# Expert up product in 16-bit pairs with the weights stationary

## The diff under test

The up product has the weights as the stationary operand (128 columns of them at a time) and 128 rows moving, so its result stands in PSUM with the hidden units on partitions. The copy out and the four transposes of it are gone, and ReLU reads PSUM directly. Rows (times 2^10) and weights (times a power of two for each expert) are held as pairs of 16-bit floats. The power comes from sums of absolute weights, which are taken in the feed-forward part with 4-bit rounding: eight loads of 512 KB, eight sums on ScalarE, a store and a load of the sums, six operations on VectorE. ReLU takes the inverse scale as its scale operand. Splits of weights are made in two operations where the up and down halves differ in type.

```diff
-        xeT_hi = sb("xeT_hi", [P, 2, KD, P], F32R, moe)
-        xeT_lo = sb("xeT_lo", [P, 2, KD, P], F32R, moe)
+        xeT_hi = sb("xeT_hi", [P, 2, KD, P], F16, moe)
+        xeT_lo = sb("xeT_lo", [P, 2, KD, P], F16, moe)
...
+        w1_e = eh_w[:, :, 0:KD].bitcast(F16).rearrange("p e k (a n) -> p e k a n", a=2)
...
+            for e in range(EXPERTS):
+                sp.wait_ge(w1_seen, e)
+                sp.dma_start(w1_raw[:, :].rearrange("p (k n) -> p k n", k=KD), I["L1_ffn_W1"][e].rearrange("(k p) n -> p k n", p=P)).then_inc(ld["w1"], 16)
+            sp.wait_ge(w1_seen, EXPERTS)
+            sp.dma_start(tops, w1_top[:, :]).then_inc(ld["w1"], 16)
+            sp.wait_ge(ld["w1"], W1_LOADS + 16 * EXPERTS + 16)
+            sp.dma_start(w1_raw[:, :], tops.rearrange("(a p) e -> a (p e)", a=1).broadcast_to([P, P * EXPERTS])).then_inc(ld["w1"], 16)
...
+            def w1_scales():
+
+                dve.wait_ge(ld["w1"], W1_LOADS + 16 * (EXPERTS + 2))
+                ch.link(dve.tensor_reduce(w1_top[:, :], w1_raw[:, :].rearrange("p (r e) -> p e r", e=EXPERTS), AX.X, ALU.max))
+                ch.link(dve.tensor_scalar(w1_top[:, :], w1_top[:, :], W_LEAST, None, ALU.max))
+                ch.link(dve.tensor_scalar(w1_top[:, :].bitcast(I32), w1_top[:, :].bitcast(I32), EXPONENT, None, ALU.bitwise_and))
+                ch.link(dve.tensor_scalar(w1_up[:, :].bitcast(I32), w1_top[:, :].bitcast(I32), EXPONENT, None, ALU.bitwise_xor))
+                ch.done(dve.tensor_scalar(w1_down[:, :], w1_top[:, :], 1.0 / (W_TOP * X_UP), None, ALU.mult))
+                dve.tensor_scalar(w1_up[:, :], w1_up[:, :], W_TOP / 2, None, ALU.mult).then_inc(w1_seen, 1)
...
+                if t == SCALED_AT:
+                    w1_scales()
...
             def weights_low(e):
                 dve.wait_ge(mo["hi"], EARLY_E * PIECES + e - EARLY_E + 1)
-                dve.tensor_tensor(el_w[:, e], two_parts(el_w[:, e]), two_parts(eh_w[:, e]), ALU.subtract).then_inc(mo["weights"], 1)
+                dve.scalar_tensor_tensor(out=w1_e[:, e, :, 1], in0=two_parts(el_w[:, e, 0:KD]), scalar=w1_up[:, e:e + 1],
+                                         in1=w1_e[:, e, :, 0], op0=ALU.mult, op1=ALU.subtract)
+                dve.tensor_tensor(el_w[:, e, KD:], two_parts(el_w[:, e, KD:]), two_parts(eh_w[:, e, KD:]), ALU.subtract).then_inc(mo["weights"], 1)
...
+                        if piece < KD:
+                            raw_w = two_parts(el_w[:, e, piece])
+                            for dst in (w1_e[:, e, piece, 0], raw_w):
+                                ins = act.activation(dst, raw_w, ACT.Copy, scale=w1_up[:, e:e + 1])
...
+            def w1_sum(e):
+
+                act.wait_ge(ld["w1"], W1_LOADS + 16 * (e + 1))
+                act.activation(w1_raw[:, :], w1_raw[:, :], ACT.Abs, accum_out=w1_top[:, e:e + 1]).then_inc(w1_seen, 1)
...
-            def h_out(j):
-                act.wait_ge(mo["up"], j + 1)
-                if j >= 2:
-                    act.wait_ge(mo["ht"], j - 1)
-                act.activation(eh[:, j % 2], ps[:, j % 2], ACT.Copy).then_inc(mo["h"], 1)
...
                 for f in range(FH):
-                    ins = act.activation(ehid[:, j % 2, f], ps[:, 2 + j % 2, f * P:(f + 1) * P], ACT.Relu, bias=eb1_now[:, j % 2, f:f + 1])
+                    ins = act.activation(ehid[:, j % 2, f], ps[:, j % 2, f * P:(f + 1) * P], ACT.Relu, bias=eb1_now[:, j % 2, f:f + 1],
+                                         scale=eb1_now[:, j % 2, FH:])
...
-            for j in range(SLOTS + 1):
-                if j < SLOTS:
-                    bias_of(j)
-                    h_out(j)
-                if j >= 1:
-                    relu_t(j - 1)
+            for j in range(SLOTS):
+                bias_of(j)
                 if j + 2 < SLOTS:
                     x_high(j + 2)
+                relu_t(j)
...
-            def up_w(w, e, k):
-                return w[:, bass.ds(e, 1), k].rearrange("p a n -> p (a n)")
+            def up_w(e, k, part, f):
+                return w1_e[:, bass.ds(e, 1), k, part, f * P:(f + 1) * P].rearrange("p a n -> p (a n)")
...
-                    pe.wait_ge(mo["h"], j - 1)
-                for k in range(KD):
-                    ins = three(ps[:, j % 2], xeT_hi[:, j % 2, k], xeT_lo[:, j % 2, k], up_w(eh_w, e, k), up_w(el_w, e, k), k == 0, k == KD - 1)
-                ins.then_inc(mo["up"], 1)
-
-            def h_transpose(j):
-                pe.wait_ge(mo["h"], j + 1)
-                if j >= 2:
                     pe.wait_ge(mo["relu"], j - 1)
                 for f in range(FH):
-                    ins = pe.transpose(ps[:, 2 + j % 2, f * P:(f + 1) * P], eh[:, j % 2, f * P:(f + 1) * P], ident[:, :])
-                ins.then_inc(mo["ht"], 1)
+                    for k in range(KD):
+                        ins = three(ps[:, j % 2, f * P:(f + 1) * P], up_w(e, k, 0, f), up_w(e, k, 1, f),
+                                    xeT_hi[:, j % 2, k], xeT_lo[:, j % 2, k], k == 0, k == KD - 1)
+                ins.then_inc(mo["up"], 1)
```

More of the change, by code:

```diff
@@ L71 @@
 CREDIT = 4
+W1_LOADS = 32
+FIRST_SUM = 2
+SCALED_AT = 12
+X_UP = 2.0 ** 10
+W_TOP = 2.0 ** 14
+W_LEAST = 2.0 ** -100
+EXPONENT = 0x7F800000
 FIRST_ROWS = 4
@@ L291, in build @@
         assert ffn.at <= at_wq
+        w1_raw = Region(RAW_AT + 14336).put("w1_raw", [P, KD * HID], F32)
+        scales = Region(RAW_AT + 12 * W4)
+        w1_top = scales.put("w1_top", [P, EXPERTS], F32)
+        w1_up = scales.put("w1_up", [P, EXPERTS], F32)
+        w1_down = scales.put("w1_down", [P, EXPERTS], F32)
+        assert scales.at <= 229376
         moe = ExitStack()
@@ L296, in build @@
         rT = sb("rT", [P, RB, KD, P], F32, moe)
-        xeT_hi = sb("xeT_hi", [P, 2, KD, P], F32R, moe)
-        xeT_lo = sb("xeT_lo", [P, 2, KD, P], F32R, moe)
-        eb1 = sb("eb1", [P, EXPERTS, FH], F32, moe)
+        xeT_hi = sb("xeT_hi", [P, 2, KD, P], F16, moe)
+        xeT_lo = sb("xeT_lo", [P, 2, KD, P], F16, moe)
+        eb1 = sb("eb1", [P, EXPERTS, FH + 1], F32, moe)
         src_row = sb("src_row", [P, SLOTS], I32, moe)
@@ L313, in build @@
         at_row = sb("at_row", [P, TOPK, TILES], F32, moe)
-        beyond_att = sb("beyond_att", [P, ATT_REST], F32, moe)
+        beyond_att = sb("beyond_att", [P, ATT_REST + 504], F32, moe)
         el_w = sb("el_w", [P, EXPERTS, KD + FH // 2, HID], F32R, moe)
@@ L331, in build @@
         xin = rn[:, YRING:YRING + RING]
-        eb1_now = sb("eb1_now", [P, 2, FH], F32, moe)
-        eh = sb("eh", [P, 2, HID], F32, moe)
+        eb1_now = sb("eb1_now", [P, 2, FH + 1], F32, moe)
         ehid = sb("ehid", [P, 2, FH, P], F32, moe)
@@ L339, in build @@
         moe.close()
+        w1_e = eh_w[:, :, 0:KD].bitcast(F16).rearrange("p e k (a n) -> p e k a n", a=2)
+        tops = nc.dram_tensor("tops", [P, EXPERTS], F32).ap()
         x_rows = nc.dram_tensor("x_rows", [TOK, D], F32).ap()
@@ L356, in build @@
         kp = sems("kp", "k_ready k_used kT_ready v_ready b_ready b_used v3_ready c_ready c_used zero spread table cast rest")
-        tanh_ready = sem("tanh_ready")
+        tanh_ready, w1_seen = sem("tanh_ready"), sem("w1_seen")
         ATT_NAMES = ("xn xt xhi xlo q qhi qlo scores shifted exp hi lo pt pev pv norm ot othi otlo wo res")
@@ L375, in build @@
         rt = sems("r", "const xn xt full logit logits_out gates prob both rank spread picked rows meta")
-        mo = sems("e", "hi weights xt xhi xlo up h ht bias relu split down y acc")
+        mo = sems("e", "hi weights xt xhi xlo up bias relu split down y acc")
         block = ctx.enter_context(nc.Block())
@@ L474, in _ @@
             barrier(sp, 2)
+            sp.wait_ge(fw["wt"], W_TILES)
+            for e in range(EXPERTS):
[5 more added lines that the diff above has]
+            sp.dma_start(w1_raw[:, :], tops.rearrange("(a p) e -> a (p e)", a=1).broadcast_to([P, P * EXPERTS])).then_inc(ld["w1"], 16)
             barrier(sp, 3)
@@ L486, in _ @@
             sp.dma_start(rank[:, :], I["c_rank"]).then_inc(ld["rank"], 16)
-            sp.dma_start(eb1[:, :, :], I["L1_ffn_b1_cols"].rearrange("p (e f) -> p e f", f=FH)).then_inc(ld["eb"], 16)
+            sp.dma_start(eb1[:, :, 0:FH], I["L1_ffn_b1_cols"].rearrange("p (e f) -> p e f", f=FH)).then_inc(ld["eb"], 16)
             for e in range(EARLY_E, EXPERTS):
@@ L955, in x_low @@
                 src = ps[:, 6 + j % 2, 0:D].rearrange("p (k n) -> p k n", k=KD)
-                dve.tensor_tensor(xeT_lo[:, j % 2], src, two_parts(xeT_hi[:, j % 2]), ALU.subtract).then_inc(mo["xlo"], 1)
+                dve.scalar_tensor_tensor(out=xeT_lo[:, j % 2], in0=src, scalar=X_UP, in1=xeT_hi[:, j % 2],
+                                         op0=ALU.mult, op1=ALU.subtract).then_inc(mo["xlo"], 1)
             def h_split(j):
@@ L1074, in both_halves @@
                         pool.wait_ge(mo["hi"], t - 3)
```

(41 more changed lines are left out.)

## The computation

```python
raw_gate = softmax(einsum('btd,de->bte', x, gate))          # 8 experts
topk_scores, topk_idx = top_k(raw_gate, 2)                  # 2 for each row
h = relu(einsum('btd,edh->beth', x, W1) + b1[None, :, None, :])   # W1: 8 x 256 x 512
expert_out = einsum('beth,ehd->betd', h, W2) + b2[None, :, None, :]
out = einsum('bte,betd->btd', gate_topk, expert_out)
```

## The kernel as it stood

| | before |
|---|---|
| time of the profiled execution / its span | 693.36 us / 691.6 us |
| TensorE matmul busy, whole span | 588.2 us (85%) |
| VectorE / ScalarE / GpSimd busy | 506.4 / 355.2 / 309.6 us |
| 555 to 660 us (experts): TensorE, VectorE, ScalarE, GpSimd busy of 105 us | 105.0, 54.0, 60.6, 56.5 us |
| granted TensorE clock, 555 to 660 us | 1.00 of 2.4 GHz |
| second attention (330 to 500 us, 170 us): TensorE, VectorE, ScalarE busy | 149.1, 122.3, 87.6 us |

### Profiler output for the unedited kernel

One profiled execution on the slowest core, in us unless ns is written; L12 is line 12 of the kernel. 1 busy time (PEld: TensorE's weight loads), 2 busy tenths in 40 slices (PEclk: granted clock), 3 DMA queues, 4 the chain that ended last, 5 costly groups with the idle time before them and its releaser, 6 DMA issues.

```text
span 691.6 us, 15496 instructions
## 1 busy us (share of the span) xinstructions
PE 588.2 (85%) x5569; PEld 527.4 (76%) x5569; DVE 506.4 (73%) x1061; ACT 355.2 (51%) x905; POOL 309.6 (45%) x308
## 2 busy tenths in 40 slices
PE   6569999899898999999857999987918999999940
PEld 4258999779897888888747999975915999999940
DVE  6668898769958999998835888885595555555537
ACT  3636676646746445544325777661223555555520
POOL 3847777848721000000013788894404555555420
PEclk9569999999999999999977999997557999999985
DMA  8060000000000000000005000000931222222229
GB/s 230 19 193 2 2 2 3 2 1 1 1 1 1 1 0 1 1 1 1 1 6 178 2 2 3 2 3 5 373 111 53 64 77 78 78 77 77 64 89 313
DMA packets 27731, 36.69 MB, mean 53 GB/s; under 512 B 4156, under 2 KB 22397, under 8 KB 27530
## 3 DMA queue, kind: packets, MB, share of 16 engines
q1 hardware_dynamic: 23914, 25.48, 11.6%
q0 software_dynamic: 3744, 10.23, 4.8%
HBM read 26.39 MB, written 9.31 MB: 52 GB/s over the span
## 4 chain that ended last, share of the span: by engine, by line
PE 57%; DVE 25%; POOL 5%; issue 5%; ACT 4%; DMA 2%; SPq 1%; POOLq 1%; DVEq 0%; ACTq 0%
PE ps L1508 13%; PE ps L1509 12%; PE ps L1510 12%; PE ps L1623 5%; PE ps L1608 5%; PE ps L1944 2%; DVE fhs L732 2%; DVE fh L788 2%; DVE x_sb L989 2%; PE ps L1886 2%; DVE fha L748 2%; DVE fh L749 1%; DVE fha L747 1%; PE ps L1630 1%; PE ps L1921 1%
## 5 line engine op out<-in xcount | busy, mean ns | idle before, releaser
L1061 POOL TENSOR_TENSOR p_lo<-prob,p_hi 128x616 f16<-128x616 f32 x64 | 87.3, 1364 | 4.0
L1024 POOL TENSOR_TENSOR rstd<-mv,eps_col 128x4 f32<-128x4 f32 (+3 forms) x11 | 2.2, 201 | 171.1 <-DVE mv L530 171.1
L1055 POOL CAST p_hi<-prob 128x616 f16<-128x616 f32 x64 | 44.7, 698 | 44.4 <-ACT prob L1241 44.3
L1150 POOL DMA_INDIRECT y_rows<-rn,dst_row x39 | 38.7, 992 | 55.8 <-DVE rn L970 55.8
L519 DVE CAST ehT_hi<-ehid 128x512 fp32r<-128x512 f32 x39 | 16.7, 428 | 61.6 <-ACT ehid L1485 61.6
L1241 ACT ACTIVATE prob<-prob 128x616 f32<-128x616 f32 x64 | 45.9, 718 | 27.4 <-DVE prob L643 27.4
L1249 ACT ACTIVATE pT<-ps 128x512 f32<-128x512 f32 (+1 forms) x96 | 46.7, 522 | 24.5 <-PE ps L1608 24.4
L643 DVE TENSOR_TENSOR prob<-ps,smax 128x308 f32<-128x308 f32 x128 | 55.2, 473 | 2.2
L1146 POOL DMA_INDIRECT rn<-x_rows,src_row x39 | 39.9, 1022 | 36.3 <-DVE dst_row L935 24.7
L1471 ACT ACTIVATE eh<-ps 128x512 f32<-128x512 f32 x39 | 23.3, 597 | 55.8 <-PE ps L1510 55.8
L638 DVE TENSOR_REDUCE smax<-ps 128x8 f32<-128x616 f32 x64 | 50.4, 788 | 0.7 <-PE ps L1510 0.7
(11 more groups left out here) (303 smaller groups left out, 2047.4 us busy)
## 6 DMA issues: line engine op xcount, KB each, us to landing
el_w<-in_L_ffn_W_dram SPq DMA_DIRECT2D x16, 512.0 KB, 7.8
eh_w<-y_rows SPq DMA_DIRECT2D x16, 256.0 KB, 5.8
x_sb<-in_x_dram SPq DMA_DIRECT2D x4, 512.0 KB, 8.0
x_rows<-rn SPq DMA_DIRECT2D x4, 512.0 KB, 9.9
out_dram<-x_sb SPq DMA_DIRECT2D x16, 128.0 KB, 3.5
stage<-in_L_xattn_W_dram SPq DMA_DIRECT2D x2, 512.0 KB, 4.2
eb<-in_L_ffn_b_dram SPq DMA_DIRECT2D x1, 1024.0 KB, 9.9
w<-in_L_ffn_w_down_dram SPq DMA_DIRECT2D x1, 704.0 KB, 9.6
```

Of the source, the lines that this page charges most:

```text
L1055: pool.tensor_copy(p_hi[:, t % 2, c], prob[:, t % 2, c]).then_inc(s["hi"], 1)
L1061: pool.tensor_tensor(p_lo[:, t % 2, c], prob[:, t % 2, c], p_hi[:, t % 2, c], ALU.subtract).then_inc(s["lo"], 1)
```

## Timing with the edit

Change in run time: +5.0%.

The changed kernel takes 725.93 us (median, 724.37 to 728.27) against 691.43 us before. The ratio is 1.0501, with a 95% interval from 1.0475 to 1.0526: slower by 5%. The profiled execution took 724.97 us, its span is 722.9 us.

The account below looks back on a forecast made before the run. TensorE was taken to set the time in the experts' stage. 691.3 - 18.7 (slots) - 1 (last slot) + 2.2 (scales) + 1 (attention copies, weight splits) = 674.8 us; predicted 675 us, between 669 and 691 us.

Parts of the forecast that it names:

- the sum of a slot: Experts' stage, TensorE: up product 1.35 us, transposes of a later slot's rows 0.13, down product 1.51, together 2.99 us.
- saves 0.48 us in each of 39 slots, 18.7 us: Experts' stage: each slot falls from 3.47 to 2.99 us, which takes 18.7 us off the kernel.
- The other side: Up product: 24 matmuls at run-time weight addresses might cost 0.09 us each, slot 3.80 us, kernel about 706 us; slower: chance 0.13.
- The operations on the scales: Feed-forward part: six operations on nearly full VectorE should show in the time, adding about 2.2 us.
- second attention and routing: Doubled copies in the second attention and split weight operations before routing were put at 1 us added.
- The last up product to the last result: Last slot: the copy and the transposes leave the chain, saving about 1 us.
- The eight sums on ScalarE: Feed-forward part: the sums fall into ScalarE's idle half, with no time added.
- they should keep up with 2.99 us: Experts' stage: engines other than TensorE lose work and should keep pace with a slot of 2.99 us.

## Review

### Why the prediction was wrong

**Main cause.** The change replaces 6 up matmuls of a slot by 24, and with them 2 fused and 2 plain register operations, which compute weight addresses from the expert's number, by 16 fused ones. TensorE's sequencer, which hands the array its instructions, needs 0.124 us from one such fused operation to the next, and 0.645 us for loading and checking the next expert's number. Its steps add up to 4.0 us in a slot, and it has no gap of over 0.25 us in the 4.24 us that the slot takes, while the array would need 2.99 us; before, the array's 3.47 us covered the sequencer's work, with 0.85 us to spare. The median slot went from 3.47 to 4.24 us, and from the first to the last transposes of expert rows it took 27.6 us longer, of 31.3 us by which the spans differ. With the up weights at build-time addresses the changed kernel took 679.55 us (slot 2.99 us) instead of 725.93 us, and with addresses computed once and still read from registers 679.42 us. In the kernel before, three added loads of the number in a slot, with no work added to the array, brought 734.43 us (one run) for 691.46 us.

**The step that failed** is the sum of a slot: "1.35 + 0.13 + 1.51 = 2.99 us". All its terms are times of the array. As such they were right to the hundredth: with build-time addresses the 24 matmuls took 1.35 us and the slot 2.99 us. What was missing is the sequencer's own sum as a second bound beside the array's: it was put at nothing, and it filled 4.24 us. So "saves 0.48 us in each of 39 slots, 18.7 us" became 0.77 us lost in each, about 30 us. The rows for it stood in the trace of before: its queue instructions, 7 fused register operations, 7 plain ones and a load in each slot, one register operation every 0.12 us within a product. I read the matmul rows alone.

The Trainium skill, page TensorE: Matmul & The Clock Gate, section Back-to-back issue gap, gives two figures for 128 columns: about 56 ns by its formula for the gap of a single matmul, and about 81 ns as the sustained pace of load and matmul pairs. The trace with build-time addresses shows 0.056 us through 24 pairs with a new 16-bit tile in two of three, so here the formula's figure holds and the 81 ns do not. The page's 81 ns would have given 1.94 us for the up product, an estimate.

**The other side.** The prediction named run-time addresses as the way to a slower kernel, with 0.09 us for each of 24 matmuls, 706 us and a chance of 0.13. The direction and the suspect were right, the mechanism and size were not: addresses read from registers ran at 0.056 us. The cost lies with computing them, it took the up product itself only to about 1.75 us, and it brought a second part that a price per matmul doesn't show: the sequencer's lead was used up by the end of the up product, so that the load of the number stood open with 0.55 us of idle array in each slot. Moving that load behind the down product changed nothing (725.01 us), because the two parts are one sum.

**The other terms.** The operations on the scales were put at 2.2 us; VectorE took 2.94 us for them, since the reduction over 1024 strided elements alone took 2.15 us. They lay on its path as said: from VectorE's first to its last product of hidden rows that stage took 133.5 to 133.6 us in the six traces with the new preparation and 131.3 us in the two without, 2.2 us longer. That the growth comes to the 2.2 us of the term is in part luck: no row of before had priced the operations, and they took more. For second attention and routing 1 us was set; from there to the first expert rows it took 183.4 to 184.0 us for 181.3 and 181.5 us, 1.9 to 2.7 us longer. The last up product to the last result took 6.8 us for 7.5 us, a gain of 0.7 us where 1 us was set. The eight sums on ScalarE (1.06 us each) did fall into its idle time. With the orientation alone put back (rows stationary again, the 16-bit pairs and their preparation kept) the kernel took 695.15 us, 1.0063 of before, so all this is small beside the slot.

**The other engines** kept up, as said in "they should keep up with 2.99 us": they ran at a slot of 2.99 us in the two variants at 679 us, with build-time addresses and with addresses computed once.

### What to carry to other kernels

Where an engine's operands are at run-time addresses, sum two things for each repeat: the time of the data path and the sequencer's, counted in register operations (0.12 us a step here), loads of numbers (0.65 us with their checks) and semaphore waits. The larger sum sets the pace here. Splitting a matmul in four splits the work of the array, but multiplies the addresses. A sequencer that still runs ahead hides its work, so look in the trace of before at how long it stands at a semaphore in each repeat: that is what a change may add for nothing. In the kernel before it stood 0.85 us; three added loads of the number, 1.94 us of its work, made the slot 1.22 us longer, so 0.72 us of them cost nothing.

### What the runs showed of the hardware

- A fused register operation is recorded with 46 ns and a plain one with 32 ns on TensorE's queue, but the next one comes 0.11 to 0.12 us later in both kernels, in the changed one's up product with one or two matmuls between.
- A weight load from an address in a register runs at the pace of one at a build-time address: with the addresses computed once the slot took 2.99 us, as with build-time addresses.
- An "issue" gap can be the sequencer's work, and a gap named after another engine too: in the kernel before with three more loads of a number on TensorE's own queue, 1.03 us were put down to a copy of ScalarE that had ended 5.2 us before.
- Six 16-bit matmuls with 512 moving columns took 1.31 us where 32-bit ones took 1.39 us.
